# Cross-attention on eight cores: value products paired, row scores one row sooner, transfers split by their source

## The chip, the cores and the metric

The kernel runs on the 8 cores of one Trainium2 chip. Each core works on its own 512 query rows of one of four batches, and no core talks to another. The metric is the device time in microseconds (us) of the slowest core. A profile is one further execution, taken by the hardware profiler. The engines of a core are TensorE (PE, with PEld for its weight loads), VectorE (DVE), ScalarE (ACT), GpSimd (POOL) and SyncE (SP, whose queue issues the DMAs here). Each runs its own program in order and waits for others on semaphores.

## What is computed

A grouped-query cross-attention layer with residual and layer norm; per batch 1024 query and 1024 key positions, width 1024, 8 key/value heads, 4 query heads on each, head size 32, all in float32:

```python
q = hidden_state @ Wq + bq
k = encoder_hidden_state @ Wk + bk
v = encoder_hidden_state @ Wv + bv
q = q.reshape(b, l, KVH, GROUPS, HD).transpose(0, 2, 3, 1, 4)
...
scores = jnp.einsum('bkgld,bksd->bkgls', q, k) * scale
scores = scores + encoder_attention_mask[:, :, None, :, :]
attn = jax.nn.softmax(scores, axis=-1)
out = jnp.einsum('bkgls,bksd->bkgld', attn, v)
out = out.transpose(0, 3, 1, 2, 4).reshape(b, l, H)
out = out @ Wo + bo
x = out + hidden_state
mu = jnp.mean(x, axis=-1, keepdims=True)
var = jnp.var(x, axis=-1, keepdims=True)
return (x - mu) * jax.lax.rsqrt(var + EPS) * gamma + beta
```

The mask of these inputs is all zero; the kernel tests that and then takes the branch that adds no mask to the key scores.

## The kernel before

**Precision.** A product in float32 quality is made from three products of high and low parts in the faster fp32r form. So a query projection is 24 matmuls (8 blocks of the width, three terms each), and the low and high parts of q and k are stacked in the contraction dimension of one matmul of 96 rows (`q_stack`, `k_stack`).

**Stages.** First K and part of Q are projected, then V in 8 tiles (line 443), then come 8 rounds, x = 0 to 7, one for each key/value head, and last the projection by Wo, residual and norm.

**A round** has 8 steps, s = 0 to 7, one for each tile of 128 keys. In a step:
- PE makes four *key scores* (`score_k`, line 472): keys on the partitions, 512 queries in the free dimension, one for each query head, in the two halves of one PSUM buffer `sc_k`. ACT takes the exponential of each into the tile `probs[s]` (line 684), and each key score waits until the exponential two before it is done.
- PE multiplies a tile with the values (`times_v`, line 483): a *value group* of 8 matmuls with weights 32 columns wide, one step late, so that tile s-1 is multiplied in step s, and tile 7 in step 0 of the next round. Each group sits between the first two and the last two key scores.
- PE makes *row scores* for a later round (`score_q`, line 418): queries on the partitions, all 1024 keys in the free dimension, two matmuls each. A round has 16 rows (4 query tiles by 4 heads). DVE takes each row's maximum (line 833), so that the exponentials of its round can be shifted. There are two PSUM buffers: row r waits until the maximum of row r-2 is done. `ROWS_AT[x][s]` says how many rows go in a step. The rows run ahead by `LEAD` = 7: step 0 of a round has row 7 of the next round, step 1 rows 8 to 10, step 2 rows 11 and 12, up to row 15 in step 4; then come rows 0 to 6 of the round after.
- In steps 6, 7, 0 and 1 PE makes a quarter (6 matmuls, line 377) of a later round's query projection. In step 1 ACT writes the high part `q_out_hi` (line 613) and DVE the low part `q_out_lo` (line 787); SP stacks both into `q_stack` (line 304, 12 transfers). In step 2 DVE splits the next block of Wq (`wq_lo`, line 783).
- In step 5 PE transposes the maxima of the next round (`turn_max`, line 426), ACT and DVE make their high and low parts (lines 666, 840), and SP writes them to two rows of `q_stack` (line 310). Row 1 of the round after waits for that.

**Sums.** The softmax's denominators are the sums of the tiles, made mostly off PE. In each of rounds 0 to 4 POOL adds tile 0 to 1, 1 to 2, and so on up to 5, each in two halves (line 757); add k waits until the values of tile k+1 are multiplied, since the tile is overwritten. DVE adds tile 6 to tile 7 in two halves (line 874, `add_pair`), as soon as tile 7's values are multiplied, in step 0 of the next round. Then POOL adds tile 5 to 7 and starts with the next round's chain. In step 4 of the next round PE sums over the keys (`sum_keys`, line 496). Round 5 leaves the last of these adds away; rounds 6 and 7 have shorter chains.

**Order around the change.** PE's order in the rounds is written out in one loop at the end of its program, by tables of numbers. DVE's order in a step: normalisation work of the round before (step 5 only), the pair (step 0), the maxima of the step's rows, `q_out_lo` (step 1), `wq_lo` (step 2). SP's order in a round x: `stack_q(x+2)`, a block of Wq, `store_max(x+1)`. Before the rounds, `V_ROWS[t]` says how many row scores go behind the first, second and third 8 matmuls of V tile t.

Of the kernel before, what the change touches and what calls it, by code (L numbers as in the profile page):

```python
# [29 lines left out]
CT = H // P  # L30
TT = CH // P
ST = L // P
# [9 lines left out]
R = R3 + 2  # L42


PAIR_AT, TURN_AT, WIDE_AT = 0, 5, 6
NORM_AT, SCALE_AT, SPLIT_AT = [5] * 7 + [3], [5] * 7 + [4], [5] * 7 + [5]
QUARTERS = 4
Q_AT = (6, 7, 0, 1)
Q_OUT_AT, WQ_HI_AT, WQ_LO_AT = 1, 7, 2

ROWS_AT = [(1, 3, 2, 2, 1, 2, 2, 3)] * 5 + [(1, 3, 2, 2, 1, 3, 2, 2), (1, 2, 2, 2, 2, 0, 0, 0), (0,) * 8]
LEAD = 7
Q_FIRST = 3

V_ROWS = ((0, 0, 0), (0, 0, 0), (1, 1, 1), (1, 1, 1), (1, 1, 1), (1, 1, 1), (1, 1, 1), (1, 1, 1))
Q2_ROWS = (3, 2)
EARLY_ROWS = 12
K_FIRST = 4
# [50 lines left out]
def cross_attention(nc, xT, x_rows, ctxT, mask, maskT, wq, wk, wv, bq, bk, bv, wo, bo, gamma, beta, identity, out):  # L109
# [3 lines left out]
    with ExitStack() as st:  # L113
# [144 lines left out]
        def _(sp):  # L258
# [36 lines left out]

            def stack_q(m):

                sp.wait_ge(q_out2, m + 1)
                if m == 0:
                    sp.wait_ge(k_projected, 4)  # L300
                wait(sp, k_scored, EXPS * (m - 2))
                for row, part in enumerate((q_out_hi, q_out_hi, q_out_lo)):
                    for h in range(HEADS):
                        sp.dma_start(f32(q_stack[m % 3][row * D:(row + 1) * D, h]), f32(part[h * D:(h + 1) * D])).then_inc(q_loaded[m % 3], 16)  # L304

            def store_max(x):

                sp.wait_ge(max_ready, x + 1)
                for part in range(2):
                    sp.dma_start(f32(q_stack[x % 3][R3 + part:R3 + part + 1]).rearrange("o h (t l) -> o (h t) l", l=P),  # L310
                                 f32(neg_max_t[max_rows(x), part])).then_inc(nm_loaded[x % 3], 16)

# [50 lines left out]
        def _(pe):  # L363
# [72 lines left out]
            for t in range(ST):  # L436
# [5 lines left out]
                for n, (k, a, w) in enumerate(terms):  # L442
                    last = nc.tensor.matmul(v_bank(t), a[:, k, keys], w[:, k], start=n == 0, stop=n == len(terms) - 1)  # L443
                    if n == len(terms) - 1:
                        last.then_inc(v_projected, 1)
                    if n % CT == CT - 1:
                        score_rows("v", t, n // CT)
                    if t == ST - 1 and n == CT - 1:
                        pe.wait_ge(v_added, 6)
                        pe.wait_ge(ones_set, 1)  # L450
                        pe.wait_ge(mask_summed, NC * TT)
                        nc.tensor.matmul(out_ps[0:D, 0:TT * NC], ones[:], mask_abs[:], start=True, stop=True).then_inc(mask_met, 1)
                    if t == ST - 1 and n == 2 * CT - 1:
                        pe.wait_ge(consts_set, 2)
                        pe.wait_ge(consts_in, 48)
                        turn_max(0)
# [56 lines left out]
            def begin_ahead(x, s, rows):  # L513
# [3 lines left out]
                if s in Q_AT:  # L517
                    m = x + Q_FIRST - (s in Q_AT[2:])
                    if m < NX:
                        q_terms(m, Q_AT.index(s))  # L520

            pe.wait_ge(v_added, ST)
            for x in range(NX):
                for s in range(ST):
# [5 lines left out]
                    if wide(x, s):  # L530
                        score_k(x, s, 2)
                        score_k(x, s, 3)
                    if s > 0:
                        times_v(x, s - 1)
                        if x == LAST:
                            sum_last(s)
                    elif x > 0:
                        times_v(x - 1, ST - 1)
                    if x > 0 and len(SUMS_AT[x - 1]) == 1 and s == SUMS_AT[x - 1][0]:
                        sum_keys(x - 1, 0)  # L540
                    if s == TURN_AT and x < LAST:
                        turn_max(x + 1)
                    if (x, s) == (0, 0):
                        begin_ahead(x, s, rows)
                    if not wide(x, s):
                        score_k(x, s, 2)
                        score_k(x, s, 3)
                    if (x, s) != (0, 0):
                        begin_ahead(x, s, rows)
                    for ahead_x, r in rows[1:2]:  # L550
                        score_q(ahead_x, r)
# [508 lines left out]
```

## Time and profile before

| | us |
|---|---|
| median of 3 runs | 382.26 (381.64 to 382.26) |
| the profiled execution, its time | 382.0 |
| its span on the slowest core (core 2) | 380.2 |
| spans of all cores | 378.1 to 380.2 |
| mean granted clock of the cores | 0.988 to 0.994 of full speed |
| busy, share of the span | PE 94%, DVE 78%, POOL 59%, ACT 54% |

The span goes from the first to the last instruction of a core. V is projected from 43.7 us on, the rounds begin at about 83, and the projection by Wo is from about 325 on. In a timeline each row gives the start, the duration, engine and line, the operation with output and inputs, how many instructions are merged, and in brackets the idle time of the engine just before with what ended it.

### The profile page before, as it was taken

How to read it: one execution, taken by the hardware profiler on the slowest of the kernel's cores; microseconds unless marked ns; L12 is line 12 of the kernel's file. 1: busy time of each engine (PE TensorE's matmuls, PEld its weight loads, DVE VectorE, ACT ScalarE, POOL GpSimd, SP SyncE). 2: the span in 40 equal slices, each digit the busy share in tenths (PEclk: the TensorE clock that was granted, in tenths of full speed). 3: DMA queues.
4: the chain of work that ended last, by engine and by line, in shares of the span. 5: the costliest groups of instructions: out<-in, count | busy, mean ns of one | idle time of the engine just before them, and what ended most of it. 6: DMA issues, size and time to landing. Idle time of an engine off the chain costs nothing.

```text
span 380.2 us, 5142 instructions; the slowest of 8 cores (378.1 to 380.2 us)
## 1 busy us (share of the span) xinstructions
PE 357.5 (94%) x1826; PEld 219.0 (58%) x1826; DVE 296.4 (78%) x432; ACT 204.8 (54%) x364; POOL 224.2 (59%) x93
## 2 busy tenths in 40 slices
PE   1999999979989999999999999999899999999992
PEld 1878899855456546546544653664344333478881
DVE  2496569985958997997999799797796549994974
ACT  3575583315756666666666666466575787530000
POOL 0000510000997999799799799979949949950000
PEclk9999999999999999999999999999899999999997
DMA  6999886300320130040022002003495330000121
GB/s 185 271 297 279 225 233 144 105 3 2 73 69 0 44 98 3 7 131 3 1 71 71 2 22 64 0 2 83 124 278 209 91 134 2 0 0 2 55 110 55
DMA packets 15740, 33.72 MB, mean 89 GB/s; under 512 B 3296, under 2 KB 4832, under 8 KB 15456
## 3 DMA queue, kind: packets, MB, share of 16 engines
q1 hardware_dynamic: 15712, 33.38, 30.9%
q8 instruction: 14, 0.23, 0.3%
q14 instruction: 14, 0.11, 0.1%
HBM read 22.75 MB, written 2.10 MB: 65 GB/s over the span
## 4 chain that ended last, share of the span: by engine, by line
PE 70%; DVE 13%; SPq 6%; issue 5%; DMA 4%; ACT 1%; DVEq 0%
PE sc_q L418 14%; PE sc_k L472 13%; PE out_misc L483 12%; PE out_misc L377 9%; DVE junk L833 4%; SPq L304 4%; PE out_misc L443 3%; PE sc_k L377 3%; PE sc_q L563 3%; PE out_misc L563 3%; PE sc_k L563 3%; PE sc_k L443 3%; DMA x_raw<-xT 3%; PE sc_q L392 2%; DVE wo_hi L883 1%
## 5 line engine op out<-in xcount | busy, mean ns | idle before, releaser
L757 POOL TENSOR_TENSOR probs<-probs 128x1024 f32<-128x1024 f32 x84 | 204.8, 2458 | 72.0 <-PE out_misc L483 55.8
L833 DVE CUSTOM_DVE_ANT_0 junk<-sc_q,mask_q 128x1024 bf16<-128x1024 f32 x122 | 145.4, 1219 | 35.5 <-PE sc_q L418 32.6
L684 ACT ACTIVATE probs<-sc_k 128x512 f32<-128x512 f32 x236 | 128.4, 597 | 81.7 <-PE sc_k L472 81.2
L472 PE MATMUL sc_k<-q_stack,k_stack 98*128 98x512 f32 x236 | 84.7, 435 | 1.0 <-ACT probs L684 1.0
L418 PE MATMUL sc_q<-k_stack,q_stack 96*128 96x512 f32 x256 | 77.3, 403 | 6.0 <-DVE row_max L833 2.8
L472 PEld LDWEIGHTS sc_k<-q_stack,k_stack 98*128 98x128 f32 x236 | 40.1, 190 | 62.4 <-ACT probs L684 53.7
L483 PE MATMUL out_misc<-probs,v_sb 128*32 128x512 f32 x512 | 69.1, 612 | 0.1
L418 PEld LDWEIGHTS sc_q<-k_stack,q_stack 96*128 96x128 f32 x256 | 45.4, 189 | 21.1 <-DVE row_max L833 6.6
L750 POOL MEMSET k_stack<- 2x8192 f32 x1 | 6.9, 6940 | 41.8 <-DVE wv_lo L811 41.8
L874 DVE TENSOR_TENSOR probs<-probs 128x1024 f32<-128x1024 f32 x14 | 24.8, 1804 | 5.0 <-PE out_misc L483 5.0
L483 PEld LDWEIGHTS out_misc<-probs,v_sb 128*32 128x32 f32 x512 | 10.2, 108 | 20.5 <-issue 19.8
L392 PE MATMUL sc_q<-ctx_hi,wk_hi 128*128 128x512 f32 x32 | 13.6, 426 | 7.6 <-ACT ctx_hi L629 7.6
L377 PE MATMUL out_misc<-x_hi,wq_hi 128*128 128x512 f32 x48 | 18.9, 394 | 0.0
L377 PE MATMUL out_misc<-x_hi,wq_lo 128*128 128x512 f32 x48 | 18.9, 394 | 0.0
L783 DVE TENSOR_TENSOR wq_lo<-wq_raw,wq_hi 128x1024 fp32r<-128x1024 f32 x8 | 16.3, 2038 | 3.2 <-ACT wq_hi L605 3.2
L377 PE MATMUL out_misc<-x_lo,wq_hi 128*128 128x512 f32 x48 | 18.8, 391 | 0.0
L744 ACT ACTIVATE std<-mv,eps 128x1 f32<-128x1 f32 x4 | 1.2, 296 | 31.3 <-DVE mv L984 31.3
L805 DVE TENSOR_TENSOR ctx_lo<-ctx_raw,ctx_hi 128x512 fp32r<-128x512 f32 x16 | 10.9, 692 | 7.7 <-ACT ctx_hi L629 7.6
L629 ACT ACTIVATE ctx_hi<-ctx_raw 128x512 fp32r<-128x512 f32 x16 | 10.1, 633 | 8.4 <-DMA ctx_raw<-ctxT 7.9
L563 PE MATMUL sc_q<-over_probs,k_stack 128*128 128x512 f32 x60 | 14.1, 392 | 0.3 <-DVE over_probs L890 0.3
L392 PE MATMUL sc_q<-ctx_hi,wk_lo 128*128 128x512 f32 x32 | 13.4, 419 | 0.0
L563 PEld LDWEIGHTS sc_q<-over_probs,k_stack 128*128 128x128 f32 x60 | 11.2, 188 | 3.1 <-DVE over_probs L890 0.8
(110 smaller groups left out, 474.0 us busy)
## 6 DMA issues: line engine op xcount, KB each, us to landing
ctx_raw<-ctxT SPq DMA_DIRECT2D x16, 256.0 KB, 9.2
wq_raw<-wq SPq DMA_DIRECT2D x8, 512.0 KB, 4.0
q_stack<-q_out_hi SPq DMA_DIRECT2D x64, 64.0 KB, 2.0
wo_raw<-wo SPq DMA_DIRECT2D x8, 512.0 KB, 12.1
x_raw<-xT SPq DMA_DIRECT2D x4, 512.0 KB, 10.8
mask_q<-mask SPq DMA_DIRECT2D x4, 512.0 KB, 12.7
q_stack<-q_out_lo SPq DMA_DIRECT2D x32, 64.0 KB, 2.0
x_res<-x_rows SPq DMA_DIRECT2D x1, 2048.0 KB, 10.9
```

Of the source, the lines that this page charges most:

```text
L377: last = nc.tensor.matmul(q_bank(m), (wq_hi, wq_lo)[w][wq_slot(m)][:, k], a[:, k], start=n == 0, stop=n == len(terms) - 1)
L392: nc.tensor.matmul(bank[2 * m + f], w[:, k, m * P:(m + 1) * P], ctx_hi[:, k, keys], start=k == 0 and n == 0, stop=False)
L418: last = nc.tensor.matmul(sc_q[r % 2][:, f * CH:(f + 1) * CH], q_stack[x % 3][0:R3, h, t * P:(t + 1) * P], k_stack[0:R3, x, f * CH:(f + 1) ...
L443: last = nc.tensor.matmul(v_bank(t), a[:, k, keys], w[:, k], start=n == 0, stop=n == len(terms) - 1)
L472: nc.tensor.matmul(k_bank(x, s, h), k_stack[0:R, x, s * P:(s + 1) * P], q_stack[x % 3][0:R, h], start=True, stop=True).then_inc(k_scored, 1)
L483: last = nc.tensor.matmul(out_ps[h * D:(h + 1) * D], v_sb[:, s, x * D:(x + 1) * D], probs[:, s, h], start=s == 0, stop=s == ST - 1, tile_p ...
L563: last = nc.tensor.matmul(tiles[t][:, cols], o_split[:, g, a, rows], (wo_first, wo_second)[w][g][:, cols], start=g == 0 and i == 0, stop=g ...
L684: nc.scalar.activation(probs[:, s, h], k_bank(x, s, h), ACT.Exp).then_inc(exp_done, 1)
L757: nc.gpsimd.tensor_tensor(flat(to)[:, cols], flat(tile)[:, cols], flat(to)[:, cols], ALU.add).then_inc(key_added, 1)
L783: nc.vector.tensor_tensor(wq_lo[wq_slot(m)][:], wq_raw[:], f32(wq_hi[wq_slot(m)][:]), ALU.subtract).then_inc(wq_lo_done, 1)
L833: nc.vector.tensor_tensor_reduce(out=(early_junk if early and r % 2 else junk[r % 2])[:], in0=sc_q[r % 2][:], in1=mask_q[:, t], scale=1.0, ...
L874: nc.vector.tensor_tensor(flat(ST - 1)[:, cols], flat(ST - 2)[:, cols], flat(ST - 1)[:, cols], ALU.add).then_inc(pair_added, 1)
```

## The change

It has five parts:
1. **Values in pairs.** In rounds 0 to 5 (`PAIRED`) tiles 0 and 1 are multiplied one behind the other in step 2, and no value group is in step 1. Tiles 6 and 7 are multiplied together in step 0 of the next round, up to round 5's step 0, and no group is in step 7 of rounds 0 to 4.
2. **Fillers between.** In steps 1 and 7 that have lost their value group, the first row and the quarter projection stand between the two pairs of key scores, and no longer behind the second.
3. **One row sooner.** In the V projection row 0 goes behind tile 1, and the middle row of tile 7 is left out, so that all rows there move up by one place; the transposition of the maxima moves by one matmul.
4. **Round 5** takes the row numbers of the rounds before it: step 5 has 2 rows and not 3, step 7 has 3 and not 2.
5. **High parts sent when written.** The 8 transfers of `q_out_hi` wait for ACT's write only, those of `q_out_lo` for DVE's. In the same way for the high and the low part of the maxima.

```diff
+PAIRED = 6
...
-ROWS_AT = [(1, 3, 2, 2, 1, 2, 2, 3)] * 5 + [(1, 3, 2, 2, 1, 3, 2, 2), (1, 2, 2, 2, 2, 0, 0, 0), (0,) * 8]
+ROWS_AT = [(1, 3, 2, 2, 1, 2, 2, 3)] * 6 + [(1, 2, 2, 2, 2, 0, 0, 0), (0,) * 8]
...
-V_ROWS = ((0, 0, 0), (0, 0, 0), (1, 1, 1), (1, 1, 1), (1, 1, 1), (1, 1, 1), (1, 1, 1), (1, 1, 1))
+V_ROWS = ((0, 0, 0), (0, 0, 1), (1, 1, 1), (1, 1, 1), (1, 1, 1), (1, 1, 1), (1, 1, 1), (1, 0, 1))
...
             def stack_q(m):
 
-                sp.wait_ge(q_out2, m + 1)
+                sp.wait_ge(q_out1, m + 1)
...
                 for row, part in enumerate((q_out_hi, q_out_hi, q_out_lo)):
+                    if row == 2:
+                        sp.wait_ge(q_out2, m + 1)
                     for h in range(HEADS):
...
             def store_max(x):
 
-                sp.wait_ge(max_ready, x + 1)
-                for part in range(2):
+                for part, written in enumerate((max_high, max_ready)):
+                    sp.wait_ge(written, x + 1)
...
-                    if t == ST - 1 and n == 2 * CT - 1:
+                    if t == ST - 1 and n == 2 * CT - 2:
...
+            def values(x, s):
+
+                if s == 0 and 0 < x < PAIRED:
+                    times_v(x - 1, ST - 2)
+                if s == 0 and x > 0:
+                    times_v(x - 1, ST - 1)
+                if s == 2 and x < PAIRED:
+                    times_v(x, 0)
+                if s > 1 or (s == 1 and x >= PAIRED):
+                    if s < ST - 1 or x + 1 >= PAIRED:
+                        times_v(x, s - 1)
+
...
-                    if s > 0:
-                        times_v(x, s - 1)
-                        if x == LAST:
-                            sum_last(s)
-                    elif x > 0:
-                        times_v(x - 1, ST - 1)
+                    values(x, s)
+                    if x == LAST and s > 0:
+                        sum_last(s)
...
-                    if (x, s) == (0, 0):
+                    between = s in (1, ST - 1) and x + (s > 1) < PAIRED or (x, s) == (0, 0)
+                    if between:
                         begin_ahead(x, s, rows)
                     if not wide(x, s):
                         score_k(x, s, 2)
                         score_k(x, s, 3)
-                    if (x, s) != (0, 0):
+                    if not between:
                         begin_ahead(x, s, rows)
```

How it moves PE's instructions. From the last row of step 1 to the middle of step 2 in round 1, before. `sc_k` rows are key scores, `sc_q<-k_stack` rows are row scores, `out_misc<-probs` rows are a value group (four heads, in two rows of the list):

```order
L418 MATMUL sc_q<-k_stack,q_stack_62 128x512 [waits q_maxed]
L418 MATMUL sc_q<-k_stack,q_stack_62 128x512
L472 MATMUL sc_k<-q_stack_61,k_stack 128x512 [waits exp_done] x2
L483 MATMUL out_misc<-probs,v_sb 32x512 [waits exp_done]
L483 MATMUL out_misc<-probs,v_sb 32x512 x3
L472 MATMUL sc_k<-q_stack_61,k_stack 128x512 [waits exp_done] x2
```

The same place in the changed kernel:

```order
L421 MATMUL sc_q<-k_stack,q_stack_62 128x512 [waits q_maxed]
L421 MATMUL sc_q<-k_stack,q_stack_62 128x512
L475 MATMUL sc_k<-q_stack_61,k_stack 128x512 [waits exp_done] x2
L486 MATMUL out_misc<-probs,v_sb 32x512 [waits raw_out,exp_done]
L486 MATMUL out_misc<-probs,v_sb 32x512 x3
L486 MATMUL out_misc<-probs,v_sb 32x512 [waits exp_done]
L486 MATMUL out_misc<-probs,v_sb 32x512 x3
L475 MATMUL sc_k<-q_stack_61,k_stack 128x512 [waits exp_done] x2
```

The value group of tile 0, with its wait `raw_out`, now stands behind the last row of step 1 and in front of tile 1's.

SP's queue in round 0, before, from the query transfers for round 2 to the maxima's:

```order
L304 DMA q_stack_62<-q_out_hi 32x512 [waits q_out2]
L304 DMA q_stack_62<-q_out_hi 32x512 x7
L304 DMA q_stack_62<-q_out_lo 32x512 x4
L261 DMA wq_raw<-wq 128x1024 [waits wq_lo_done]
L310 DMA q_stack_61<-neg_max_t 1x16x128 [waits max_ready]
L310 DMA q_stack_61<-neg_max_t 1x16x128
```

And in the changed kernel:

```order
L307 DMA q_stack_62<-q_out_hi 32x512 [waits q_out1]
L307 DMA q_stack_62<-q_out_hi 32x512 x7
L307 DMA q_stack_62<-q_out_lo 32x512 [waits q_out2]
L307 DMA q_stack_62<-q_out_lo 32x512 x3
L262 DMA wq_raw<-wq 128x1024 [waits wq_lo_done]
L313 DMA q_stack_61<-neg_max_t 1x16x128 [waits max_high]
L313 DMA q_stack_61<-neg_max_t 1x16x128 [waits max_ready]
```

No transfer changes its place in the queue; the waits for the low parts have moved behind the high parts.

## Rows read from the trace of the kernel before

**Rows 1.** The page's first part: busy time, share of the span, instructions

```profile
PE 357.5 (94%) x1826; PEld 219.0 (58%) x1826; DVE 296.4 (78%) x432; ACT 204.8 (54%) x364; POOL 224.2 (59%) x93
```

**Rows 2.** Waits, POOL for DVE: us in total, times, longest

```profile
POOL probs L757 <- DVE probs L874: 11.5, 5, 2.3
```

**Rows 3.** Timeline of POOL, the first adds of chains and the restarts

```profile
94.57 2.40 POOL L757 TENSOR_TENSOR probs<-probs 128x1024 f32<-128x1024 f32 x1 [45.42 <-PE out_misc L483]
...
121.94 2.39 POOL L757 TENSOR_TENSOR probs<-probs 128x1024 f32<-128x1024 f32 x1 [2.30 <-DVE probs L874]
...
126.88 2.40 POOL L757 TENSOR_TENSOR probs<-probs 128x1024 f32<-128x1024 f32 x1 [0.20 <-PE out_misc L483]
...
154.27 2.41 POOL L757 TENSOR_TENSOR probs<-probs 128x1024 f32<-128x1024 f32 x1 [2.30 <-DVE probs L874]
...
181.87 2.41 POOL L757 TENSOR_TENSOR probs<-probs 128x1024 f32<-128x1024 f32 x1
186.57 2.41 POOL L757 TENSOR_TENSOR probs<-probs 128x1024 f32<-128x1024 f32 x1 [2.30 <-DVE probs L874]
...
218.88 7.29 POOL L757 TENSOR_TENSOR probs<-probs 128x1024 f32<-128x1024 f32 x3 [2.30 <-DVE probs L874]
...
251.15 4.75 POOL L757 TENSOR_TENSOR probs<-probs 128x1024 f32<-128x1024 f32 x2 [2.30 <-DVE probs L874]
```

**Rows 4.** Timeline of DVE, round 3, steps 0 and 1

```profile
182.58 3.92 DVE L874 TENSOR_TENSOR probs<-probs 128x1024 f32<-128x1024 f32 x2
186.42 1.21 DVE L833 CUSTOM_DVE_ANT_0 junk<-sc_q,mask_q 128x1024 bf16<-128x1024 f32 x1
...
187.56 1.21 DVE L833 CUSTOM_DVE_ANT_0 junk<-sc_q,mask_q 128x1024 bf16<-128x1024 f32 x1
...
189.14 1.22 DVE L833 CUSTOM_DVE_ANT_0 junk<-sc_q,mask_q 128x1024 bf16<-128x1024 f32 x1 [0.36 <-PE sc_q L418]
```

**Rows 5.** Timeline of PE and PEld, round 3, steps 1, 2 and 4

```profile
188.32 1.25 PE L418 MATMUL sc_q<-k_stack,q_stack 96*128 96x512 f32 x4
...
188.84 0.30 PEld L418 LDWEIGHTS sc_q<-k_stack,q_stack 96*128 96x128 f32 x2 [0.32 <-DVE row_max L833]
...
189.42 0.63 PE L472 MATMUL sc_k<-q_stack,k_stack 98*128 98x512 f32 x2
189.98 1.06 PE L483 MATMUL out_misc<-probs,v_sb 128*32 128x512 f32 x8
190.98 0.74 PE L472 MATMUL sc_k<-q_stack,k_stack 98*128 98x512 f32 x2
...
196.18 1.06 PE L483 MATMUL out_misc<-probs,v_sb 128*32 128x512 f32 x8
197.07 1.04 PE L496 MATMUL out_misc<-probs,ones 128*32 128x512 f32 x8
```

**Rows 6.** Timeline of PEld and PE, rounds 0 and 1, steps 1 and 2

```profile
88.09 0.19 PEld L472 LDWEIGHTS sc_k<-q_stack,k_stack 98*128 98x128 f32 x1 [0.30 <-ACT probs L684]
...
93.39 1.07 PE L483 MATMUL out_misc<-probs,v_sb 128*32 128x512 f32 x8
...
125.70 1.07 PE L483 MATMUL out_misc<-probs,v_sb 128*32 128x512 f32 x8
```

**Rows 7.** The chain that ended last: start, us, what

```profile
146.00 1.39 PE out_misc L377 x6
147.39 0.93 PE sc_q L418 x4
```

**Rows 8.** Timeline of PEld and PE, the waits before row scores

```profile
50.61 0.30 PEld L418 LDWEIGHTS sc_q<-k_stack,q_stack 96*128 96x128 f32 x2 [0.28 <-issue]
...
76.42 0.73 PE L418 MATMUL sc_q<-k_stack,q_stack 96*128 96x512 f32 x2 [0.49 <-DVE neg_max_t L840]
...
105.88 1.21 PE L418 MATMUL sc_q<-k_stack,q_stack 96*128 96x512 f32 x4 [1.21 <-DMA q_stack<-q_out_lo]
...
268.83 1.04 PE L418 MATMUL sc_q<-k_stack,q_stack 96*128 96x512 f32 x2 [1.00 <-DVE row_max L833]
```

## Prediction

> **What bounds the kernel now.** A reader who stops at the page sees TensorE (PE) busy for 94% of the span and looks for PE time [rows 1]. I read the waits next. GpSimd (POOL) is busy for only 59%, but between its first add and its last it hardly rests, and what it waits for is odd: five times VectorE (DVE), each time 2.3 us [rows 2]. So I read POOL's timeline. POOL chains the exponentials of a round together, ten half-tile adds, then has to wait until DVE has added tile 6 to tile 7, then makes two more adds into tile 7 and goes straight on with the next round. I call the start of those two adds the **restart**. The restarts of rounds 1 to 5 are at 121.94, 154.27, 186.57, 218.88 and 251.15: steps of 32.33, 32.30, 32.31 and 32.27 us [rows 3]. Inside one step nothing is loose: the chain's last add begins at 181.87 and takes 2.41, the restart follows 2.30 later, at 186.57 [rows 3]. DVE's two tile-7 adds are queued from 182.58, but end together only at 186.4, that is 2.1 us after POOL's last add ended, and the two last 3.92 where the following row maxima take 1.14 each [rows 4]. They got going when POOL's add was over. So rounds 1 to 5 form a loop through POOL: 12 adds, some 30.0 us, and 2.3 us for the pair. PE has a few tenths to spare in every round and loses them waiting: in step 1 the weights of row 10 wait 0.32 us for a row maximum [rows 5]. PE's work is not what sets the round, though PE is nearly as long.
>
> The Trainium skill ("SBUF — State Buffer", section "SBUF: two separate sides") says that a DVE instruction with two SBUF inputs and a GpSimd instruction exclude each other for a whole instruction. The trace agrees: 3.92 us for two adds queued behind one of POOL's. Had the pair shared the port instead, it would have been done as POOL's chain ended and the step would be about 30.3 us by POOL, so PE would set the round and the second rival below would be the forecast.
>
> **The pairing, steps 2 and 0.** What PE saves: a lone value group takes 1.00 us from its start to the next pair of key scores; followed by another group of 32-column tiles it takes 0.89 [rows 5]. Two further savings of about 0.1 us each are the way in (0.56 from key scores to values against 0.46 for two full matmuls at 0.23) and the first weights behind it, not hidden [rows 5, 7]. Together 0.31 us per pairing, 11 pairings (5 in step 0, 6 in step 2): 3.4 us of PE time.
>
> What it moves matters more. POOL's first add of a round needs tiles 0 and 1 both multiplied. Before, tile 0's values were behind PE in step 1 and only tile 1's stood between row 10 and POOL. Now both come after row 10. Row 10 is not free: it needs the maximum of row 8, and DVE makes rows 7 and 8 right after the pair. Chain from a restart, by the round at 186.57: row 8's maximum begins at 187.56 and PE loads row 10's weights at 188.84, 2.27 after the restart; the next key scores at 189.42 (+0.58), the first value group +0.56 (189.98) [rows 4, 5]; a value group followed by another +0.89 [rows 5]; from a group's start to POOL's add +1.18 (125.70 to 126.88) [rows 3, 6]. Before: 2.27+0.58+0.56+1.18 = 4.59, under the roughly 4.9 us that POOL needs for its own two adds (121.94 to 126.88 is 4.94 with 0.20 of waiting in it, so 4.74 and a semaphore hop of 0.16) [rows 3]. So POOL did not wait for PE. Now: 4.59+0.89 = 5.48. POOL waits 0.58 more every round, and since the restart hangs on the chain's end, the loop gets 0.58 longer: 32.88. Four steps join restarts 1 to 5, the first already began 0.04 late: 0.54+3x0.58 = **+2.3 us**. The saved PE time turns into longer waits of PE before rows 9 and 10. Could PE be early at row 10? No: it waits for row 8 already (0.32), and with the value group out of step 1 it arrives earlier, not later.
>
> The pairing in step 0 brings the last value group of a round no later: there is slack there: DVE's pair was queued at 182.58 and POOL's chain ended only at 184.28, 1.7 us later [rows 3, 4], and the step is now 0.58 longer. It costs and brings nothing; without the 1.7 us its 5 x 0.31 would count in full, as in rival C.
>
> **Start and end of the loop.** POOL's first add of all starts 1.18 after tile 1's values (93.39 to 94.57) [rows 3, 6]. PE's key score at 88.09 still waits for ScalarE [rows 6]; behind it come one row (0.46), six projections (1.39), two key scores (0.46), two rows (0.93), key scores with their edge (0.6), and the first value group 0.89: 93.04, or **-0.35 us** [rows 5, 7]. Behind restart 5 PE is the limit again, and the way from row 10 on has one value group more in it: **+0.89 us**.
>
> **Round 5's rows.** A row leaves step 5, where it waited 1.00 us [rows 8]; with its 0.46 and 0.11 of weights that is 1.57. It comes back in step 7, where in round 5 there are no projections between rows: the third row needs the maximum of the first, 0.82 from score to DVE (188.32 to 189.14) plus 1.28 from DVE's start to the next weights (187.56 to 188.84), less the 0.93 of two rows: a wait of 1.17, and 0.46 [rows 4, 5, 7]. Net 0.06, taken as 0; from -1.0 (no wait) to +0.6 (step 6's rows wait too).
>
> **Row scores one row sooner.** Row 0 cannot go before its key rows have landed: it already loads its weights 0.28 late [rows 8]. All rows keep their times, the V projection moves behind them by eight matmuls, and the transposed maxima come a little earlier relative to the end; the 0.49 us wait of PE for them [rows 8] goes, and a wait of about 1 us before row 0 takes its place, with half of it hidden. I take 0, bounds -0.5 and +0.6.
>
> **High parts sent when written.** The one place where PE visibly waits for such a transfer is round 0, 1.21 us [rows 8]; the high part is written before the low part, and eight of the twelve transfers need only it, so the wait goes. But it lies between two times that POOL's chain sets (94.57 and 121.94), where PE has slack: worth 0 here, 1.2 if PE set the round. SP's waits move from one semaphore to another; a queue that starts earlier holds nobody up.
>
> **Sum**, on the profiled execution (span 380.2, time 382.0; the median of the runs is 382.26, 0.3 above): 382.0 -0.35 +2.3 +0.89 +0 = **384.8 us**. A difference below 0.2%, 0.76 us, could not be told from none.
>
> **Rivals.** (A) The forecast. (B) **The second value group still reaches POOL in time**: the loop stays at 32.3 and only the ends change: 382.0-0.35+0.89 = 382.5. For it: the margin of the argument is 0.58 us per round, and if row 10 were not held (its wait was 0.32 us) PE could run ahead; against it, the hold is a true dependence and was there in rounds 2 to 5. It decides at 0.58 us. (C) **PE sets the round**, POOL's steady step being an echo of PE's own: then the savings count, 382.0-3.4-1.2 = 377.4. For it: PE at 94%, and the whole drawn chain is PE's; against it, POOL's waits of exactly 2.30 and its unbroken adds. Beside it stands the Trainium skill, "TensorEngine Tiling (Array Packing)", section "Key Properties": changing the tiling mode drains the array. By that rule 11 drains fewer are gain, and rows 5 show such a cost, 0.1 us at each edge; where POOL sets the pace it buys nothing. (D) **DVE starves too**: rows 11 and 12 come later behind two value groups, DVE idles, and its wq_lo split then waits for a whole POOL add (2.4) more; if the loop through DVE reaches 33.3, four steps give +4.0: 382.0-0.35+4.0+0.89 = 386.5.
>
> **Numbers.** A 0.67, D 0.07, B 0.17, C 0.09. Slower by over 0.2% holds A and D, and a little of A falls short: 0.73. Within 0.2%: B and that remainder, 0.18. Faster: 0.09. The range takes A with the bounds of the row and start terms (-1.5, +1.2), most of B below and most of D above: 382.2 to 386.2.
>
> **What would show it.** In the changed profile POOL's first add of a round waits for PE by 0.5 to 0.6 us in rounds 2 to 4, restarts lie 32.9 apart, POOL's waits for PE grow from 4 to some 8; PE waits longer before row 9 or 10 in step 1; the 1.21 us wait in round 0 is gone and restart 2 is where it was. Restarts 32.3 apart mean B; under 32.0 mean C and that the loop was read wrongly; over 33.2, D.

## The result and the profile after

| | before | changed |
|---|---|---|
| median of 6 runs each, us | 381.98 (381.59 to 382.32) | 385.21 (384.83 to 387.64) |
| profiled execution, us | 382.0 | 385.28 |
| its span, slowest core, us | 380.2 (core 2) | 383.5 (core 3) |

The changed kernel is slower: ratio 1.0101, 95% interval 1.0071 to 1.0131 (a ratio here is estimated with its interval and is not the quotient of the two medians, which is 1.0085). The forecast was 384.8. All medians here leave out runs in which one die, or both, ran slowly at a lower clock throughout. The lines of the changed kernel are numbered some 3 to 13 higher: POOL's adds are L770, DVE's pair L887, row maxima L846, row scores L421, key scores L475, values L486.

The page's first part, which answers to [rows 1]:

```profile
PE 355.6 (93%) x1826; PEld 220.2 (57%) x1826; DVE 301.0 (79%) x432; ACT 203.1 (53%) x364; POOL 227.2 (59%) x93
```

PE's work became 1.9 us shorter, and the span 3.3 us longer. What grew are waits: POOL's for PE, and the weight loads' for row maxima (us in total, times, longest). Before:

```profile
POOL probs L757 <- PE out_misc L483: 55.8, 4, 45.4
```

```profile
PEld sc_q L418 <- DVE row_max L833: 6.6, 12, 1.4
```

And in the changed kernel:

```profile
POOL probs L770 <- PE out_misc L486: 61.2, 8, 46.0
...
POOL probs L770 <- DVE probs L887: 8.1, 5, 2.3
```

```profile
PEld sc_q L421 <- DVE row_max L846: 16.5, 18, 1.9
```

POOL now waits 8 times for PE and not 4, and its waits for DVE became shorter, 8.1 us where it was 11.5 [rows 2]. The timeline of POOL, first adds of chains and restarts, in place of [rows 3]:

```profile
93.93 26.07 POOL L770 TENSOR_TENSOR probs<-probs 128x1024 f32<-128x1024 f32 x10 [45.98 <-PE out_misc L486]
121.16 4.69 POOL L770 TENSOR_TENSOR probs<-probs 128x1024 f32<-128x1024 f32 x2 [1.16 <-DVE probs L887]
128.20 26.16 POOL L770 TENSOR_TENSOR probs<-probs 128x1024 f32<-128x1024 f32 x10 [2.35 <-PE out_misc L486]
155.52 4.71 POOL L770 TENSOR_TENSOR probs<-probs 128x1024 f32<-128x1024 f32 x2 [1.16 <-DVE probs L887]
160.94 25.11 POOL L770 TENSOR_TENSOR probs<-probs 128x1024 f32<-128x1024 f32 x10 [0.71 <-PE out_misc L486]
188.35 4.74 POOL L770 TENSOR_TENSOR probs<-probs 128x1024 f32<-128x1024 f32 x2 [2.30 <-DVE probs L887]
193.79 26.18 POOL L770 TENSOR_TENSOR probs<-probs 128x1024 f32<-128x1024 f32 x10 [0.70 <-PE out_misc L486]
221.13 4.73 POOL L770 TENSOR_TENSOR probs<-probs 128x1024 f32<-128x1024 f32 x2 [1.16 <-DVE probs L887]
...
253.96 4.73 POOL L770 TENSOR_TENSOR probs<-probs 128x1024 f32<-128x1024 f32 x2 [2.30 <-DVE probs L887]
```

The restarts lie 34.36, 32.83, 32.78 and 32.83 apart, where before it was 32.3. The new link is the wait of 0.70 us at the chain's first add: before, POOL went from the restart's two adds to the next chain with 0.20 or nothing between [rows 3]. In round 3, PE from step 1 to the values, which answers to [rows 5]:

```profile
189.46 0.74 PE L421 MATMUL sc_q<-k_stack,q_stack 96*128 96x512 f32 x2 [0.45 <-DVE row_max L846]
190.61 0.74 PE L421 MATMUL sc_q<-k_stack,q_stack 96*128 96x512 f32 x2 [0.41 <-DVE row_max L846]
191.19 0.63 PE L475 MATMUL sc_k<-q_stack,k_stack 98*128 98x512 f32 x2
191.75 1.93 PE L486 MATMUL out_misc<-probs,v_sb 128*32 128x512 f32 x16
```

From the restart at 188.35: row 10 starts at +2.26, the key scores at +2.84, the two value groups at +3.40, POOL's first add (193.79) at +5.44. The forecast's chain was 2.27, 2.85, 3.41, 5.48. PE arrives early and waits 0.45 and 0.41 us for DVE, and DVE then idles before row 11, behind the two value groups:

```profile
194.98 1.23 DVE L846 CUSTOM_DVE_ANT_0 junk<-sc_q,mask_q 128x1024 bf16<-128x1024 f32 x1 [1.47 <-PE sc_q L421]
```

### The profile page after: what moved, and what is told of

Same layout as the page of the kernel before. It is cut to its first block, busy times and chain, and to the rows that moved or that the text cites. A ratio compares the mean times of both kernels' runs of the same rounds, so it can differ in the third digit from the quotient of the medians.

```text
span 383.5 us, 5142 instructions; the slowest of 8 cores (379.8 to 383.5 us)
## 1 busy us (share of the span) xinstructions
PE 355.6 (93%) x1826; PEld 220.2 (57%) x1826; DVE 301.0 (79%) x432; ACT 203.1 (53%) x364; POOL 227.2 (59%) x93
## 4 chain that ended last, share of the span: by engine, by line
PE 62%; DVE 22%; issue 9%; DMA 3%; SPq 2%; ACT 1%; DVEq 0%
PE sc_q L421 13%; PE out_misc L486 12%; PE sc_k L475 10%; DVE junk L846 9%; PE out_misc L380 5%; DVE probs L887 4%; PE sc_k L446 3%; DMA x_raw<-xT 3%; PE out_misc L446 3%; PE sc_q L576 3%; PE out_misc L576 3%; PE sc_k L576 3%; PE sc_k L380 2%; PE sc_q L395 2%; DVE wo_hi L896 1%
## 5 line engine op out<-in xcount | busy, mean ns | idle before, releaser
L770 POOL TENSOR_TENSOR probs<-probs 128x1024 f32<-128x1024 f32 x84 | 207.8, 2494 | 73.5 <-PE out_misc L486 61.2
L846 DVE CUSTOM_DVE_ANT_0 junk<-sc_q,mask_q 128x1024 bf16<-128x1024 f32 x122 | 144.8, 1219 | 31.8 <-PE sc_q L421 28.5
L421 PE MATMUL sc_q<-k_stack,q_stack 96*128 96x512 f32 x256 | 78.9, 405 | 10.2 <-DVE row_max L846 8.8
L475 PE MATMUL sc_k<-q_stack,k_stack 98*128 98x512 f32 x236 | 83.7, 431 | 1.0 <-ACT probs L697 1.0
L475 PEld LDWEIGHTS sc_k<-q_stack,k_stack 98*128 98x128 f32 x236 | 40.9, 190 | 53.9 <-ACT probs L697 45.2
L486 PE MATMUL out_misc<-probs,v_sb 128*32 128x512 f32 x512 | 67.1, 613 | 0.1
L421 PEld LDWEIGHTS sc_q<-k_stack,q_stack 96*128 96x128 f32 x256 | 45.2, 189 | 27.9 <-DVE row_max L846 16.5
L887 DVE TENSOR_TENSOR probs<-probs 128x1024 f32<-128x1024 f32 x14 | 30.5, 2213 | 6.6 <-PE out_misc L486 6.6
L486 PEld LDWEIGHTS out_misc<-probs,v_sb 128*32 128x32 f32 x512 | 11.5, 110 | 23.4 <-issue 22.3
L796 DVE TENSOR_TENSOR wq_lo<-wq_raw,wq_hi 128x1024 fp32r<-128x1024 f32 x8 | 15.3, 1914 | 2.9 <-ACT wq_hi L618 2.9
```

The lines of the kernel that those rows point to most:

```text
L421: last = nc.tensor.matmul(sc_q[r % 2][:, f * CH:(f + 1) * CH], q_stack[x % 3][0:R3, h, t * P:(t + 1) * P], k_stack[0:R3, x, f * CH:(f + 1) ...
L475: nc.tensor.matmul(k_bank(x, s, h), k_stack[0:R, x, s * P:(s + 1) * P], q_stack[x % 3][0:R, h], start=True, stop=True).then_inc(k_scored, 1)
L486: last = nc.tensor.matmul(out_ps[h * D:(h + 1) * D], v_sb[:, s, x * D:(x + 1) * D], probs[:, s, h], start=s == 0, stop=s == ST - 1, tile_p ...
L770: nc.gpsimd.tensor_tensor(flat(to)[:, cols], flat(tile)[:, cols], flat(to)[:, cols], ALU.add).then_inc(key_added, 1)
L796: nc.vector.tensor_tensor(wq_lo[wq_slot(m)][:], wq_raw[:], f32(wq_hi[wq_slot(m)][:]), ALU.subtract).then_inc(wq_lo_done, 1)
L846: nc.vector.tensor_tensor_reduce(out=(early_junk if early and r % 2 else junk[r % 2])[:], in0=sc_q[r % 2][:], in1=mask_q[:, t], scale=1.0, ...
```

## A second thing: where the clock was low

The first of the four steps is 34.36. In it the granted clock drops to half for some 3.4 us, so that its mean from 120 to 130 us is 0.83 (after the PE, PEld, DVE, ACT and POOL busy times: PEclk, DMA share, GB/s):

```profile
120.00:130.00 10.00, 8.15 (x34) 3.47 (x32) 6.93 (x11) 3.83 (x7) 6.49 (x3) 0.83 0.25 61
```

In the kernel before the same drop lay elsewhere:

```profile
265.00:275.00 10.00, 8.85 (x39) 3.77 (x35) 7.69 (x15) 5.05 (x10) 9.71 (x5) 0.83 0.45 116
```

There PE had just waited 1.00 us at 268.83 [rows 8]. In the changed kernel the spell comes behind a wait of 1.44 us and falls on the value pair, 3.13 us instead of 1.93 (timeline of PE, the slowest core):

```profile
122.28 0.73 PE L421 MATMUL sc_q<-k_stack,q_stack 96*128 96x512 f32 x2 [1.44 <-DVE row_max L846]
...
124.95 3.13 PE L486 MATMUL out_misc<-probs,v_sb 128*32 128x512 f32 x16
```

Six of the eight cores have such a spell in each of the two profiles. The two others of the changed kernel have none, though PE waits there too. On one of them, core 2 (span 379.8), POOL's restarts are:

```profile
119.10 4.72 POOL L770 TENSOR_TENSOR probs<-probs 128x1024 f32<-128x1024 f32 x2 [1.16 <-DVE probs L887]
...
151.86 4.72 POOL L770 TENSOR_TENSOR probs<-probs 128x1024 f32<-128x1024 f32 x2 [1.16 <-DVE probs L887]
...
250.24 4.72 POOL L770 TENSOR_TENSOR probs<-probs 128x1024 f32<-128x1024 f32 x2 [2.30 <-DVE probs L887]
```

So I cut every core's span at POOL's first add and at restarts 1 and 5, and took means. "Undisturbed" are the cores without such a spell. Each kernel is one profile, on more than one chip. Spans are given to 0.1 us, so that the last part is good to a few hundredths. The first add varies more: in the profiles of the kernel before and of runs 4, 10, 11 and 12, which have the same instructions up to there but for run 12's transfers, its mean lies between 93.28 and 93.87.

| kernel, us | first add | to restart 1 | restarts 1 to 5, undisturbed | from restart 5 to the end, undisturbed |
|---|---|---|---|---|
| before | 93.87 | 27.38 | 129.15 | 127.83 |
| changed | 92.85 | 27.25 | 131.19 | 129.50 |
| run 1, tile 1 first | 91.82 | 27.24 | 129.04 | 129.08 |
| run 2, step 0 paired | 92.86 | 27.24 | 128.57 | 127.87 |
| run 10, round 5's rows | 93.71 | 27.38 | 129.12 | 127.99 |
| run 11, step 0 paired alone | 93.28 | 27.32 | 128.69 | 127.73 |

Before, the spell costs the last part 1.18 us (129.01 against 127.83, six cores); in the changed kernel it costs restarts 1 to 5 1.58 us (132.77 against 131.19). The last part is 0.2 longer there in the mean, but by two of the six cores alone (4 and 5, 130.1); the four others have the 129.5 of the undisturbed ones.

## The experiments

The theory (T1): rounds 1 to 5 are a loop through POOL, and tile 0's values behind row 10 lengthen it. The main rival (R): it is PE's own order, or what that order does to DVE, that costs. Times are medians. Those of the kernel before, taken beside them, were 381.65 us for runs 1 to 4, 381.79 for runs 5, 6, 9 and 10, and 382.46 for runs 7, 8, 11 and 12.

**Run 1. The same pairing, tile 1 first.**

```diff
                 if s == 2 and x < PAIRED:
+                    times_v(x, 1)
                     times_v(x, 0)
+                    return
...
-                if s == 0:
+                if s == first_tile(x):
                     wait(pe, raw_out, x)
...
-                    pool.wait_ge(pv_done, ST * x + k + 2)
+                    pool.wait_ge(pv_done, ST * x + k + 2 - (k == 0 and x < PAIRED))
```

Tile 1 then also opens the accumulation, and ACT waits for tile 0's values one group longer before it overwrites that tile; these two lines are left out of the diff.

> The changed kernel, but in step 2 of rounds 0 to 5 tile 1 is multiplied before tile 0, and POOL's first add waits for tile 1 alone... POOL's add 0 to 1 overwrites tile 1 only, tile 0 is read by PE and POOL both. So POOL can begin one value group (0.89 us) sooner, while PE's work and its order in whole groups stay the same. If the loop through POOL sets the rounds: POOL's waits for PE of 0.7 us in rounds 1 to 4 go, the restarts lie 32.3 apart and not 32.8, and the first add of round 0 starts 0.9 sooner. Time 385.2 - 0.9 - 4 x 0.5 = 382.3 us; up to 383.5 if the spell of low clock near 125 us still falls on a value pair; the extra value group at the end (0.89) stays. If it is the pairing itself, by PE's own time or by what it does to DVE, that costs: 385.2, restarts 32.8 apart.

Measured: 380.66 us (6 runs), 0.9971 of before (0.9948 to 0.9993). POOL on core 2, which has no low clock in its rounds:

```profile
151.38 29.98 POOL L776 TENSOR_TENSOR probs<-probs 128x1024 f32<-128x1024 f32 x12 [2.30 <-DVE probs L893]
183.66 29.98 POOL L776 TENSOR_TENSOR probs<-probs 128x1024 f32<-128x1024 f32 x12 [2.30 <-DVE probs L893]
215.94 29.98 POOL L776 TENSOR_TENSOR probs<-probs 128x1024 f32<-128x1024 f32 x12 [2.30 <-DVE probs L893]
```

Twelve adds without a gap, and 32.28 us a step. PE does the same work in the same slots, and it still waits (0.41 us before row 10), but POOL gets its first tile one value group sooner, and the whole loss is gone: 385.21 to 380.66, and 1.0101 to 0.9971 of the kernel before. This is the run that decides for T1. It came out 1.6 us below the expectation: 0.3 of it since the start moved by 1.03 and the loop by 2.15 where 0.9 and 2.0 were expected, 0.4 in the last part; the rest, 0.9, I put down to the low clock, which hit two cores of eight here and not six.

**Runs 2 and 3. One half of the pairing each.** Run 2 pairs in step 0 alone (first diff), run 3 in step 2 alone (second); the fillers stand between the key scores only where a value group has gone:

```diff
-                if s == 2 and x < PAIRED:
-                    times_v(x, 0)
-                if s > 1 or (s == 1 and x >= PAIRED):
+                if s > 0:
```

```diff
-                if s == 0 and 0 < x < PAIRED:
-                    times_v(x - 1, ST - 2)
...
-                    if s < ST - 1 or x + 1 >= PAIRED:
-                        times_v(x, s - 1)
+                    times_v(x, s - 1)
```

> The changed kernel with the pairing in step 0 alone: tiles 6 and 7 together in step 0 of the next round, tile 0 again in step 1 and tile 1 in step 2. If all the loss comes from tile 0's values standing behind row 10: restarts 32.3 apart, no extra value group at the end, so the time of the kernel before, 382.0 (381.5 to 382.5). If the pairing in step 0 costs as well (DVE's pair gets its tiles later, or PE waits more before rows 7 to 9), it stands between 382.5 and 385.

> The changed kernel with the pairing in step 2 alone: tile 6 is again multiplied in step 7, tile 7 in step 0. If the loss is that of the value group behind row 10: 385.2 as in the changed kernel (384.7 to 385.8), restarts 32.8 apart. If the pairing in step 0 carries part of the loss: under 384.5.

Measured: run 2 379.71 us (10 runs), 0.9952 of before (0.9931 to 0.9973); run 3 385.38 (2 runs, no interval), with 131.31 us from restart 1 to 5 where the changed kernel has 131.19. What the change costs in the loop is in step 2. The pairing in step 0 was expected to be free and gains. Run 2, POOL:

```profile
120.98 30.95 POOL L768 TENSOR_TENSOR probs<-probs 128x1024 f32<-128x1024 f32 x12 [1.17 <-DVE probs L885]
153.09 31.05 POOL L768 TENSOR_TENSOR probs<-probs 128x1024 f32<-128x1024 f32 x12 [1.16 <-DVE probs L885]
```

POOL waits 1.17 us for DVE and not 2.30, and its twelve adds take 1.0 longer: one add of the pair now runs ahead of POOL's last add. The pair is queued sooner, 4.64 us before the restart at 185.30; before, it was 3.99 (182.58 to 186.57 [rows 3, 4]):

```profile
180.66 4.57 DVE L885 TENSOR_TENSOR probs<-probs 128x1024 f32<-128x1024 f32 x2 [0.33 <-PE out_misc L486]
```

A step is 32.15 (on the slowest core 32.11 to 32.21). The low clock is nearly gone as well: of 80 core records of run 2, 1 has a mean granted clock of 0.991 or less, of the kernel before beside it 48 of 112.

**Run 4. POOL slower, nothing else.** The kernel before with four memsets in a row on POOL in the middle of each chain of rounds 0 to 4:

```diff
+                    if x < 5 and k == 3:
+                        for i in range(4):
+                            wait(pool, rested, 4 * x + i)
+                            nc.gpsimd.memset(mask_junk[:].bitcast(F32), 0.0).then_inc(rested, 1)
                     add(k, k + 1)
```

> The kernel before, with four small memsets one behind the other on POOL ahead of its fourth tile (add 3 to 4) in rounds 0 to 4, about 1.2 us in each round (an estimate from the 6.94 us of the memset of 8192 elements, 0.22 each, and 0.1 for each wait). Nothing is added on any other engine. If POOL's loop sets the rounds: each restart step grows by the whole of it, 32.3 to 33.5, and the time by five times it, 382.0 + 6.0 = 388.0. If PE sets the rounds and POOL only follows: 382.0 and steps of 32.3, or less than a third of the 6 us.

Measured: 387.33 us (4 runs), 1.0133 of before (1.0096 to 1.0170), that is 5.7 more.

```profile
144.03 1.42 POOL L769 MEMSET mask_junk<- 128x256 f32 x4
145.41 10.63 POOL L758 TENSOR_TENSOR probs<-probs 128x1024 f32<-128x1024 f32 x4
157.21 20.19 POOL L758 TENSOR_TENSOR probs<-probs 128x1024 f32<-128x1024 f32 x8 [1.17 <-DVE probs L879]
...
190.65 20.17 POOL L758 TENSOR_TENSOR probs<-probs 128x1024 f32<-128x1024 f32 x8 [1.16 <-DVE probs L879]
```

The memsets hold POOL for 1.49 us (143.92 to 145.41) and each step grows by 1.14 (33.44). The loop is POOL's. A part of the 0.35 that is missing is the wait of 1.17 in place of 2.30, as in run 2; the rest is not settled. The first add to restart 1 grew by 1.19 (28.57), which makes 5.7 with the four steps.

**Runs 5 and 6. POOL's two last adds left to PE.** In the changed kernel (run 5) and in the one before (run 6) rounds 0 to 4 sum tiles 5 and 7 apart on PE:

```diff
-ADDS = [6] * (NX - 3) + [5, 4, 3]
-SUMS_AT = [(4,)] * (NX - 3) + [(3, 4), (3, 3, 3)]
+ADDS = [5] * (NX - 2) + [4, 3]
+SUMS_AT = [(3, 4)] * (NX - 2) + [(3, 3, 3)]
```

> The changed kernel with shorter sums: rounds 0 to 4 leave away POOL's two adds behind the pair, as round 5 does, and PE sums tiles 7 and 5 apart (8 more matmuls of 32 columns in step 3 of the next round). POOL's loop is gone: 10 adds, 25 us, in a round. Then PE sets the rounds. Its busy time in a round was 31.7 us (31.55 and 31.77); with one more group, 0.9 to 1.0, 32.6 to 32.8 us for a round, about the 32.8 of the changed kernel: 384.7 to 385.5 if row maxima do not hold PE; with the waits that PE had before rows 9 and 10 still there, up to 387. To be set beside the next run.

> The kernel before with the same shorter sums. PE was busy for 31.86 and 32.06 us of a round of 32.3; with one more group 32.8 to 33.1, so +0.5 to +0.8 in each of five rounds: 384.7 to 386. With POOL out of the way the pairing should be worth its PE time: the run before it is 1.5 to 4 us shorter than this one (0.31 for each of 11 pairings, and what was moved in the start and round 0). If the changed order costs PE or DVE something of its own, whatever POOL does, the two are equal or the changed order is the slower one.

Measured: run 5 385.51 us (3 runs), 1.0110 (1.0083 to 1.0136); run 6 382.33 (9 runs), 1.0018 (1.0002 to 1.0034). Run 6 was missed by over 2 us, and the order of the two is R's, not T1's. The windows of one round, of run 5 and of run 6 (length, then busy PE, PEld, DVE, ACT, POOL):

```profile
193.39:226.22 32.83, 32.41 (x170) 17.54 (x171) 28.75 (x42) 19.93 (x37) 24.52 (x11) 1.00 0.15 40
```

```profile
191.33:223.78 32.45, 32.45 (x170) 17.33 (x170) 28.21 (x43) 20.14 (x37) 24.52 (x10) 1.00 0.18 43
```

Run 6 is PE at its limit. In run 5 PE waits 0.4 us in each round before row 10. Why, DVE's timeline shows: its pair still meets POOL's last adds, takes 4.02 us and not 2.3, and the row maxima stand behind it:

```profile
183.88 4.02 DVE L887 TENSOR_TENSOR probs<-probs 128x1024 f32<-128x1024 f32 x2 [0.33 <-PE out_misc L486]
187.82 1.21 DVE L846 CUSTOM_DVE_ANT_0 junk<-sc_q,mask_q 128x1024 bf16<-128x1024 f32 x1
```

So with POOL's restart gone, a second limit at the same place was 32.83 us as well, and this pair of runs does not tell T1 from R, as run 1 does. It asked for a pair in which POOL is out of the way of DVE too.

**Runs 7 and 8. POOL's adds cut to half.** In the changed kernel (first) and in the one before (second). The other half of each sum is left out, so that these two kernels do not compute the layer:

```diff
+                    cols = slice(cols.start, cols.start + L // 2)
                     nc.gpsimd.tensor_tensor(flat(to)[:, cols], flat(tile)[:, cols], flat(to)[:, cols], ALU.add).then_inc(key_added, 1)
```

> The changed kernel with POOL's adds cut to half their columns (512 of each 1024); the other half of each sum is left out, so the sums of the softmax are not whole. PE's and DVE's programs are untouched, and POOL is far from setting anything. In the changed kernel with shorter sums PE still waited 0.41 us for a row maximum in step 1 of a round of 32.83, since DVE's pair, 4.0 us for two adds, still met POOL's last adds. Here the pair should take 2.3 us, and PE's rounds are its work alone: 32.42 less one group of 0.95 is 31.5, against 32.83 in the changed kernel, 379.5 to 380.5 us in all. If the 32.83 us of the changed kernel are not POOL's doing: steps of 32.8 and 385 here too.

> The kernel before with the same cut of POOL's adds. The prediction gave PE 0.31 us for each pairing, 0.62 in a round: then a round of the run before this one is 0.62 shorter than one here, and the whole 3.4 us shorter. The pair of runs with shorter sums says otherwise: PE was busy for 32.50 us of a round before and 32.42 after, a saving of 0.08 in a round. Then the rounds are 31.55 here against 31.47 there, and the two times lie within 1 us of each other, apart from the start.

Measured: the changed order 374.0 us (one run, no interval), the old order 379.94 (6 runs), 0.9930 of before (0.9902 to 0.9958). Two rounds each, first of the changed order, then of the old one:

```profile
149.19:180.68 31.49, 31.15 (x162) 17.79 (x162) 27.04 (x43) 19.93 (x37) 16.20 (x13) 1.00 0.17 43
180.68:211.99 31.31, 31.13 (x162) 17.78 (x162) 26.79 (x43) 19.90 (x37) 16.19 (x13) 1.00 0.17 43
```

```profile
151.94:184.01 32.07, 31.73 (x165) 17.44 (x169) 27.03 (x43) 20.26 (x38) 16.22 (x13) 1.00 0.15 42
184.01:216.09 32.08, 31.73 (x165) 17.44 (x169) 26.88 (x43) 20.35 (x38) 16.21 (x12) 1.00 0.16 42
```

PE's round is 31.40 against 32.08, its busy time 31.14 against 31.73. The forecast's 0.62 us for two pairings is measured at 0.59, and my later reading of 0.08 from runs 5 and 6 was wrong. Busy time there is not work alone: step 1 of round 3, from its first exponential to the next step's, takes 4.63 us in run 5 and 3.77 in run 7 (core 2 of each) for the same instructions, and only 0.41 of that shows as a wait of PE. The new order is the better one for PE as soon as POOL and DVE do not hold it. Of the 5.9 us between the two kernels some 1.5 are the low clock, which hits four cores of eight in the last part of run 8 (129.67 against 128.12) and none of run 7. Where it does not hit, the first add is 0.8 sooner, the way to restart 1 1.9 shorter (the transfers' wait of 1.21 lies there), restarts 1 to 5 2.5 shorter and the last part 0.7 longer: -4.5, where rival C had -4.6. C was right about the worth of the savings and wrong about who sets the round. Run 8's rounds are 32.08 us where 31.55 was expected. Run 7's are 31.40, near the 31.5 expected, and yet its time is 5.5 us below the expectation: its first add to restart 1 is 3.3 us shorter than in the changed kernel (23.95 for 27.25), which was not counted, and the low clock is gone; that is most of it. DVE's pair takes 2.36 us for two adds here:

```profile
178.23 2.36 DVE L888 TENSOR_TENSOR probs<-probs 128x1024 f32<-128x1024 f32 x2 [0.33 <-PE out_misc L486]
180.51 1.22 DVE L847 CUSTOM_DVE_ANT_0 junk<-sc_q,mask_q 128x1024 bf16<-128x1024 f32 x1
```

**Runs 9 to 12. Parts alone, on the kernel before.** Part 3 (row 0 sooner), part 4 (round 5's rows), the pairing in step 0, part 5 (transfers); their diffs are those lines of the change.

> The kernel before with part 3 alone (row 0 behind V tile 1, the middle row of tile 7 left out, the transposition one matmul sooner). The prediction took 0 for it (-0.5 to +0.6) and -0.35 for the start of POOL's first add from pairing and filler together. In the changed kernel and in the run with the pairing in step 0 alone that first add began 0.64 and 0.85 sooner. If this part carries it: first add at 93.9 or sooner, time 381.4 or less (before about 382.0). If the prediction's zero holds: first add at 94.5, 382.0.

> The kernel before with part 4 alone: round 5 with two rows in step 5 and three in step 7. Prediction's value 0, from -1.0 to +0.6. In the changed kernel round 5's waits for row maxima were four (0.60, 1.45, 0.73, 0.54 us) where before there was one of 1.00 on PE and 1.44 on its weight loads; if that is the rows' doing and on the path, 382.0 + 0.6 or more; if they are echoes of the later value group, 382.0 or below.

> The kernel before with the pairing in step 0 alone, and nothing else of the change. With the other parts it ran at 0.9952 of the time before (380.2 us) and restarts of 32.15 where before they are 32.30, since DVE's first add of the pair slipped in between two of POOL's. If that gain is the pairing's in step 0: restarts of 32.15 here too and 0.9970 or less, 380.7 to 381.3. The prediction said it costs and brings nothing: 382.0 then, and the gain is the other parts' (two of them alone gave 0.9992 and 0.9986).

> The kernel before with part 5 alone: high parts are sent when they are written. Prediction: the 1.21 us wait of PE in round 0 goes, and the time stays, 382.0 (restart 1 is where POOL's chain sets it). If PE set the rounds it would be 1.2 less, 380.8.

| | us (runs) | ratio to before |
|---|---|---|
| part 3 | 381.38 (8) | 0.9992 (0.9969 to 1.0015) |
| part 4 | 380.46 (11) | 0.9986 (0.9972 to 0.9999) |
| pairing in step 0 | 381.00 (8) | 0.9977 (0.9953 to 1.0001) |
| part 5 | 381.19 (9) | 0.9970 (0.9949 to 0.9991) |

Part 3: no difference in time. The first add came at 93.36 in the mean of the cores, which lies within the spread of the unchanged starts (93.28 to 93.87). Counted from the first matmul of V's projection it is clearer: 50.16 us, against 50.55 before and 50.51 to 50.59 in runs 4, 10, 11 and 12. So part 3 takes 0.4 us off the start. Part 5: restarts 1 to 5 took 129.06 and the last part 127.71 on its undisturbed cores, nearly as before (129.15 and 127.83). The first add to restart 1 is 27.23, where before and in runs 9 and 10 it is 27.38: with PE's wait for the transfer gone, DVE's pair is queued sooner in that round, and on all eight cores POOL's wait at restart 1 is 1.16 and not 2.30, as in run 2. That is 0.15 us; the interval leaves out 1 by more, and the rest stays open. The pairing in step 0 gives restarts 32.17 apart without any other part, so that 0.5 us in four steps is its own. Part 4 is the odd one: it makes the last part 0.16 longer on undisturbed cores, and the kernel not slower. Of 200 core records of the kernel before that were taken beside it, 71 had a mean granted clock of 0.991 or less (median span 379.3 us, the others 378.0); with part 4 it is 2 of 88. The wait of 1.00 us in step 5 [rows 8], behind which the low clock came, is gone; one of 1.02 stands in step 7, and no low clock follows it:

```profile
274.35 0.73 PE L418 MATMUL sc_q<-k_stack,q_stack 96*128 96x512 f32 x2 [1.02 <-DVE row_max L833]
```

## Why the prediction came out, point by point

- **What bounds the kernel: right.** POOL's loop, shown by runs 1 and 4.
- **The loop term, +2.3: measured +2.04** (129.15 to 131.19), as 4 x 0.51. The link was there to 0.04 us (5.44 for 5.48), POOL's extra wait was 0.7 as it needs 4.74 for its adds. The step came out at 32.80 instead of 32.88.
- **The pairing in step 0, taken as 0: a miss.** It shortens restarts 1 to 5 by 0.5 us (runs 2 and 11, 32.15 and 32.17 a step). The prediction had found DVE's slack of 1.7 us and held it for worthless; with the pair queued sooner, one of its adds gets in ahead of POOL's last one. In the changed kernel this happens in some of the rounds only (waits of 1.16 and of 2.30), and a step with it is 32.76 where one without it is 32.81 (core 2), since the chain's ten adds take 26.16 us then and not 25.11.
- **The start, -0.35: measured -1.15** (-1.02 at the first add, -0.13 to restart 1). From the first matmul of V's projection to the first add it is -0.70 (49.85 for 50.55): -0.4 from part 3 (run 9), which had been taken as 0 with -0.5 as its bound, and -0.3 from pairing and filler, as forecast (-0.35). The other 0.3 of the -1.02 is there before V's projection begins and lies within the spread between profiles. The -0.13 goes with the transfers (run 12 alone has 0.15).
- **The end, +0.89: mis-sized, measured +1.67.** Up to step 5 of round 5 PE is later by 0.86, as worked out. By the first exponentials of the steps, counted from restart 5, it is later by 1.23 in step 0 of round 6: part 4 by itself has 0.38 of that there and makes it up by step 3 (run 10); the changed kernel does not. Another 0.5 is added in step 1 of round 6, where the row scores wait for maxima behind DVE's pair. Run 1 has the 1.23 and not the 0.5, 1.25 in all; the first add of DVE's pair in that round takes 3.40 us in the changed kernel (core 2) and 2.87 in run 1 (core 4).
- **Round 5's rows, 0: right on undisturbed cores** (+0.16 in run 10), but behind the later value group their delay stayed in (0.38 above), and the low clock that they take away was not in the sum.
- **The low clock: not in the forecast at all.** It moved from the last part (1.18) into the loop (1.58, and 0.23 at the end in the mean): +0.6 us on six of eight cores.
- **Transfers, 0: nearly.** The wait of 1.21 us in round 0 is gone in the changed kernel, and POOL's chain did set restart 1; but the way there became 0.13 shorter (27.25 against 27.38), since one add of DVE's pair now gets in between POOL's. Run 12 has that 0.15 alone, and its ratio of 0.9970 says more than its trace explains.

The sum of what was measured: -1.15 +2.04 +1.67 +0.6 = +3.2, the forecast's +2.8. That the forecast lies only 0.4 us below the measured 385.21 is in part luck: the start and the end were both too small by 0.8, with opposite signs, and the loop's 0.26 too much stands against 0.6 for a low clock that the sum did not know. What was understood is the loop and its link. Rival B fell with the restarts. Rival D did not come: DVE idled 1.47 us before row 11, but the steps stayed under 33.2, except where the low clock fell into one (34.36). Its 386.5 also lay outside the range up to 386.2 that was said to hold most of it. C is answered above.

The best of the versions that compute the whole layer is run 2: the change without the pairing in step 2, 0.9952 of the time before (0.9931 to 0.9973), 379.71 us.

## What to carry to other kernels

An engine at 59% busy can set the pace of a kernel whose TensorE is at 94%: look for the engine whose work and waits add up to the same number in every round, and follow what its first instruction of a round needs. When work is grouped to save time, ask which part of the group somebody waits for, and put that part first: tile 1 ahead of tile 0 was worth 4.5 us with the same instructions, 3.6 of them by the stages of undisturbed cores. And to learn what a saving would be worth, take the true bound out of the way altogether; removing half of it (runs 5 and 6) showed the next limit and gave the wrong answer.

## What the runs showed of the hardware that I had not expected

- A DVE add of two SBUF inputs that is queued beside a row of POOL adds can get in between two of them, or has to wait for the end of the row, with some tenths of a microsecond between the cases (queued 3.99 us before the restart in the kernel before, 4.64 in run 2): over the 400 restarts of ten profiles (before, changed, runs 1 to 4 and 9 to 12; five on each core) POOL's wait was 1.16 to 1.17 us in 157 and 2.29 to 2.31 in 243, never between. Two DVE adds took 2.36 us alone; beside POOL they took 3.92 before, 4.02 in run 5 and 4.57 in run 2. The Trainium skill ("SBUF — State Buffer", section "SBUF: two separate sides") says that a DVE instruction with two SBUF inputs and a GpSimd instruction that reads SBUF exclude each other for the whole instruction; these numbers agree with it.
- A spell of about 3.4 us at half the clock (1.2 of 2.4 GHz) comes in some cores and not in others at the same place of the same program, at 269 us before and at 124 us in the changed kernel. It came behind a wait of PE of 1.0 to 1.4 us, but such waits were also there without it (cores 2 and 6 of the changed kernel, run 10). What decides is open. It cost 1.2 us in the last part of the kernel before, and 1.6 where POOL waited for the matmuls that it fell on.
